# Attention steps of a small vision transformer: transposes behind the third projection, scores behind the product of attention and tokens

## What was changed

On TensorE the transposes of unit s-1 move from behind the second to behind the third projection. The scores of unit s+1 move from behind the output tiles to directly behind `attend`, and the three output tiles of an odd step are written as one call. On ScalarE the copy of the transposes moves behind the third projection's copy, and the fourth projection's copy stands behind the exponentials in every step, where in even steps from 2 on it stood ahead of them. VectorE and GpSimd are not touched.

```diff
 # TensorE
             def step(s, it=0):
                 if s + 1 < UNITS:
-                    project(s + 1, it, 0)
-                    project(s + 1, it, 1)
+                    for j in range(3):
+                        project(s + 1, it, j)
                 if 1 <= s <= UNITS:
                     attn_transpose(s, it)
-                if s + 1 < UNITS:
-                    project(s + 1, it, 2)
                 if s % 2 == 1 and s >= 3:
                     square_sums((s - 3) // 2, it)
                 if s + 1 < UNITS:
                     project(s + 1, it, 3)
                 if 1 <= s <= UNITS:
                     attend(s - 1, it)
+                if s <= 2:
+                    keep_busy(4, 6)
+                if s + 1 < UNITS:
+                    scores(s + 1, it)
                 if s >= 3:
                     if s % 2 == 1:
-                        output_tiles((s - 3) // 2, it, (0, 1))
+                        output_tiles((s - 3) // 2, it, (0, 1, 2))
                     else:
                         output_tiles((s - 4) // 2, it, (3, 4))
-                if s <= 2:
-                    keep_busy(4, 6)
-                if s >= 3 and s % 2 == 1:
-                    output_tiles((s - 3) // 2, it, (2,))
-                if s + 1 < UNITS:
-                    scores(s + 1, it)
                 if 1 <= s <= UNITS:
                     values(s - 1, it)
 # ScalarE
             def step(s, it=0):
                 if s + 1 < UNITS:
-                    proj_copy(s + 1, it, 0)
-                    proj_copy(s + 1, it, 1)
+                    for j in range(3):
+                        proj_copy(s + 1, it, j)
                 if 1 <= s <= UNITS:
                     attn_hi(s - 1, it)
-                if s + 1 < UNITS:
-                    proj_copy(s + 1, it, 2)
-                if s % 2 == 0 and s >= 1 and s + 1 < UNITS:
-                    proj_copy(s + 1, it, 3)
                 if 0 <= s < UNITS:
                     exponentials(s, it)
-                if (s == 0 or s % 2 == 1) and s + 1 < UNITS:
+                if s + 1 < UNITS:
                     proj_copy(s + 1, it, 3)
```

## The computation

```python
Q, K, V = proj(Wq), proj(Wk), proj(Wv)          # 8 heads, 256 wide each
Q1, Q2 = Q[..., :dh], Q[..., dh:]               # dh = 128
K1, K2 = K[..., :dh], K[..., dh:]
A1 = einsum('bhqd,bhkd->bhqk', Q1, K1) * scaling
A2 = einsum('bhqd,bhkd->bhqk', Q2, K2) * scaling
attn = softmax(A1) - lam * softmax(A2)
O = einsum('bhqk,bhkd->bhqd', attn, V)
O = O / sqrt(mean(O * O) + EPS) * rms_scale * (1 - LAMBDA_INIT)
h = layernorm(h + einsum('bne,de->bnd', O.reshape(B, N, -1), Wo))
```

## The kernel as it stood

| | |
|---|---|
| median of 3 runs | 328.09 us (327.13 to 329.49) |
| profiled execution, its own time | 328.35 us |
| profiled execution, span | 326.5 us |
| TensorE matmuls busy | 307.2 us, 94% |
| VectorE busy | 225.0 us, 69% |
| ScalarE busy | 162.5 us, 50% |
| GpSimd busy | 159.2 us, 49% |
| 60.0 to 80.1 us (two attention steps), TensorE busy | 20.08 of 20.10 us |
| mean granted TensorE clock | 0.97 |

### One profiled run, no edit

One profiled execution on the slowest core, in us unless ns is written; L12 is line 12 of the kernel. 1 busy time (PEld: TensorE's weight loads), 2 busy tenths in 40 slices (PEclk: granted clock), 3 DMA queues, 4 the chain that ended last, 5 costly groups with the idle time before them and its releaser, 6 DMA issues.

```text
span 326.5 us, 6637 instructions
## 1 busy us (share of the span) xinstructions
PE 307.2 (94%) x2286; PEld 293.5 (90%) x2286; DVE 225.0 (69%) x520; ACT 162.5 (50%) x360; POOL 159.2 (49%) x167
## 2 busy tenths in 40 slices
PE   7898989999999999999999999999678999999993
PEld 7888979999999999999999998988568999999982
DVE  2987686577565676656988757387656889885355
ACT  3852547656457564575545332224416677763220
POOL 2372427765667655667644845047400544443304
PEclk9999999999999999999999999789959999999998
DMA  7921895150602406032081000005301222220042
GB/s 243 312 101 53 229 301 208 49 219 2 262 6 77 190 0 265 0 104 98 2 337 50 0 22 13 2 16 193 88 28 33 68 65 70 78 69 32 34 161 72
DMA packets 17816, 33.88 MB, mean 104 GB/s; under 512 B 2780, under 2 KB 11548, under 8 KB 16764
## 3 DMA queue, kind: packets, MB, share of 16 engines
q1 hardware_dynamic: 16572, 30.24, 28.3%
q0 software_dynamic: 1216, 3.28, 2.9%
HBM read 26.94 MB, written 6.57 MB: 103 GB/s over the span
## 4 chain that ended last, share of the span: by engine, by line
PE 73%; DVE 12%; issue 5%; POOL 3%; ACT 3%; DMA 2%; SPq 1%; DVEq 0%; ACTq 0%; POOLq 0%
PE ps L412 17%; PE ps L414 14%; PE ps L413 14%; PE ps L820 6%; PE ps L543 6%; PE ps L514 4%; PE ps L566 3%; PE ps L422 2%; DMA region<-in_x 2%; PE ps L809 2%; PE ps L528 1%; PE ps L775 1%; ACT hh L917 1%; DVE hraw L1577 1%; DVE bns L1181 1%
## 5 line engine op out<-in xcount | busy, mean ns | idle before, releaser
L1847 POOL DMA_INDIRECT result_scratch<-yrow,slot x16 | 24.6, 1535 | 52.2 <-DVE yrow L1650 52.2
L412 PE MATMUL ps<-hT,qks 128*128 128x288 f32 x128 | 39.8, 311 | 0.0
L413 PE MATMUL ps<-hT,qks 128*128 128x288 f32 x128 | 37.7, 294 | 0.0
L414 PE MATMUL ps<-hT,qks 128*128 128x288 f32 x128 | 37.7, 294 | 0.0
L917 ACT ACTIVATE oT<-ps,cst 128x288 fp32r<-128x288 f32 x32 | 16.1, 502 | 43.1 <-PE ps L414 43.1
L917 ACT ACTIVATE qkT<-ps 128x288 f32<-128x288 f32 x64 | 26.1, 411 | 20.9 <-PE ps L414 20.9
L1763 POOL TENSOR_TENSOR prob<-prob,rsum 108x648 f32<-108x648 f32 x15 | 19.1, 1271 | 35.4 <-DVE rsum L1288 35.4
L1300 DVE SCALAR_TENSOR_TENSOR hx<-ps,rinv,hx 128x256 f32<-128x256 f32 (+1 forms) x40 | 19.2, 480 | 15.2 <-PE ps L414 11.2
L1615 DVE TENSOR_TENSOR weu<-we,weu 128x1408 fp32r<-128x1408 f32 x16 | 26.0, 1625 | 2.7 <-ACT weu L917 1.0
L412 PE MATMUL ps<-weu,xcol 128*128 128x352 f32 x64 | 25.3, 395 | 1.9 <-DVE xcol L1627 1.9
L1278 DVE TENSOR_REDUCE ssum<-prob 108x6 f32<-108x648 f32 x16 | 13.1, 821 | 16.4 <-ACT prob L971 16.4
(11 more groups left out here) (199 smaller groups left out, 970.8 us busy)
## 6 DMA issues: line engine op xcount, KB each, us to landing
we<-in_wexp SPq DMA_DIRECT2D x8, 1088.0 KB, 5.8
qk_raw<-in_wqk SPq DMA_DIRECT2D x8, 512.0 KB, 7.1
slot_scratch<-zero SPq DMA_DIRECT2D x1, 2064.0 KB, 10.5
xrow<-slot_scratch SPq DMA_DIRECT2D x16, 129.0 KB, 2.1
v_raw<-in_wv SPq DMA_DIRECT2D x8, 256.0 KB, 2.9
o_raw<-in_wo SPq DMA_DIRECT2D x8, 256.0 KB, 3.2
region<-in_x SPq DMA_DIRECT2D x4, 384.0 KB, 5.8
r<-in_w SPq DMA_DIRECT2D x5, 256.0 KB, 2.9
```

The source lines that it names most:

```text
L412: nc.tensor.matmul(o, lhs[0], rhs[0], start=first, stop=False)
L413: nc.tensor.matmul(o, lhs[0], rhs[1], start=False, stop=False)
L414: return nc.tensor.matmul(o, lhs[1], rhs[0], start=False, stop=last)
L1847: G.indirect_dma_start(ys_dram, bass.IndirectOffsetOnAxis(slot[:, j:j + 1], 0), yrow[:, j % 3, :], None, bounds_check=2 * TOK + SLOTS - 1) ...
```

## Forecast, written ahead of the run

TensorE was taken to bound the attention steps, so new waits add to the time: 328.1 + 7.0 (even steps) + 2.8 (odd steps) - 0.7 (step 1) = 337.2, rounded to 337.0 us, 8 times in 10 between 334.0 and 339.5.

## On the chip

New time over old: 1.031, so slower.

The changed kernel takes 337.32 us (median of 4 runs, 335.84 to 339.82) where the kernel before took 327.61 us (4 runs, 325.44 to 329.49). The ratio is 1.031, with a 95% interval of 1.022 to 1.040: slower by 9.7 us. Each time here is the median of all runs, and each ratio is taken over the fast ones alone, so the two can differ a little.

The account below looks back on a forecast made before the run.

Parts of the forecast that it names:

- a gain of 0.7 us in step 1: Transposes in step 1: a 0.8 us projection in front takes about 0.7 us of the 1.43 us wait for the attention matrix.
- a wait put on TensorE is paid in full: Attention steps, 60 to 160 us: TensorE is practically never idle, so whatever makes it wait is added to the time.
- 1.17 us were forecast for an even step: Even steps 4 to 14: tile 4, chain and values move back by the scores' slot, 1.17 us each, 7.0 us in six.
- 0.46 us were forecast for an odd step: Odd steps 3 to 13: values start near 148.69 instead of 148.23, tile 2 filling part; 0.46 us each, 2.8 us in six.
- The starting point of 328.1 us: Whole kernel: the time before the change, to which the forecast added 7.0 and 2.8 us and took off 0.7 us.
- The forecast's strongest rival: VectorE, row sums done earlier, takes tile additions and axT closer behind the tiles; slots fill, 327.4 us; chance within 1% 0.06.

## Afterwards

### Why the prediction was right

The forecast was 337.0 us, and the time is 337.32 us. The main cause is shown: the scores had filled TensorE's wait for VectorE's axT, and they were moved away from it. With the move of the scores alone the kernel took 337.14 us, with the rest of the change alone 327.14 us, beside 328.14 us of before. One term of the sum, a gain of 0.7 us in step 1, did not come, and that the total still lands so near is partly luck, as shown below.

**What bounds the kernel.** The forecast took it from TensorE being busy 20.08 of 20.10 us in a pair of attention steps that a wait put on TensorE is paid in full. That holds: with the same matmuls in it, the mean pair went from 20.13 to 21.67 us.

**Where the wait comes from.** TensorE's product with the values needs axT, the product of attention and tokens split into two parts, and VectorE forms its low part only after it has added output tile 4 (tile 1 in odd steps) to the tokens. That takes about 1.07 us from the tile's end, and the scores used to fill it. The change put the scores ahead of the tile; tile, chain and values moved back together. In the trace of after, the values start 1.06 us behind tile 4 with TensorE idle. Forming axT ahead of the additions, with the scores left where the change put them, and making GpSimd's subtraction wait for VectorE's so that the two did not collide, brought the kernel back to 327.83 us beside 327.88 us.

**Sizes.** 1.17 us were forecast for an even step: the wait grew from 0.17 to 1.31 us, so 1.14 us. 0.46 us were forecast for an odd step: it measured 0.42 us. By the figures that the forecast gives for it (end of tile 1, its shift, the time from there to axT: 146.56 + 1.09 + 0.97 = 148.62, beside 148.23 before) it would have been 0.39 us; 0.07 us of the 0.46 have no stated source. Six pairs were to cost 9.8 us; the mean pair grew by 1.54 us, which gives 9.2 us.

**What failed: the gain of 0.7 us in step 1.** The forecast said that a projection ahead of the transposes would fill most of a 1.43 us wait for the attention matrix. It did: the wait fell to 0.64 us, and the product with the tokens began at 44.78 us instead of 45.19, although the same work of VectorE a few microseconds earlier ran 0.38 us later in this execution (41.18 instead of 40.80). But the gain was given back within the step. Timeline of the kernel after:

```profile
45.30 0.83 DVE L1265 TENSOR_TENSOR prob<-masked,smax 108x648 f32<-108x648 f32 x1
...
46.16 0.74 ACT L967 ACTIVATE prob<-prob 108x648 f32<-108x648 f32 x1 [1.61 <-DVE prob L1265]
46.81 0.39 ACT L913 ACTIVATE qkT<-ps 128x288 f32<-128x288 f32 x1
...
47.26 1.15 PEld L514 LDWEIGHTS ps<-qkT 128*108 128x108 f32 x12 [0.27 <-ACT qkT L913]
...
48.16 0.81 DVE L1313 TENSOR_TENSOR axT<-ps,axT 128x288 fp32r<-128x288 f32 x2
...
48.73 0.19 PEld L412 LDWEIGHTS ps<-axT,vs 128*128 128x128 f32 x1 [0.33 <-issue]
```

In this early step the softmax of the next unit sets the pace: ScalarE waits 1.61 us for the subtraction, its copy holds up the scores by 0.27 us, and axT stands behind the row sum. The values began at 48.73 us, where they had begun at 48.43: with the 0.38 us taken off, 0.08 us earlier. The term should have been about 0.1 us.

**What was overlooked.** In step 13 VectorE splits expert weights ahead of its subtraction of the row maximum, so the exponentials are late, and ScalarE's copy of the fourth projection stands behind them, in this odd step before as after. The scores need that copy. In their old place, behind the output tiles, they came late enough; right behind the product with the tokens they waited for it, once. Timeline of the kernel after:

```profile
173.78 1.29 PE L514 MATMUL ps<-qkT 128*108 128x108 f32 x12 [0.50 <-ACT qkT L913]
```

The same 0.50 us stand in the kernel with the scores' move alone, and no such wait in the one with the rest of the change alone, so it belongs to the scores' move and not to ScalarE's new order. With the 9.2 us of the pairs it makes 9.7 us of the 9.85 us by which the stretch from step 3 to the last transposes grew.

**Where luck came in.** The terms of the forecast, for even steps, odd steps and step 1, come to 9.1 us (7.0 + 2.8 - 0.7), and the kernel lost 9.7 us. The pairs were put 0.6 us too high, step 13 was left out (0.5 us too low), and step 1 was credited with some 0.6 us too much. The starting point of 328.1 us was 0.5 us above the later median of 327.61 us, and the sum of 337.2 us was rounded to 337.0. Each of these is small, and they partly cancel.

**The other side.** The forecast's strongest rival was that VectorE, with its row sums done earlier, would follow the tiles more closely. It doesn't: its time from the end of the tile to axT is a chain of its own work. In the kernel with the scores back in their place and the rest of the change kept, VectorE's idle time ahead of the additions between 60 and 165 us grew from 12.1 to 16.2 us, while the values of an even step waited 0.17 us as before.

### What to carry to other kernels

Work that stands on one engine between two of its steps, of which the second needs what another engine makes from the first, hides the other engine's latency. Before such filler is moved, read how long the chain behind it takes (here 1.07 us, nearly the length of the filler) and what in the other engine's in-order list stands ahead of what is waited for; an operation handed over earlier is worth nothing if its reader takes it up in its old turn. And a wait that is filled early in a pipeline gains only if the next wait downstream doesn't depend on something else.

### What the runs showed of the hardware

With axT formed ahead of the tile additions, and the scores in their new place, VectorE's subtraction of two SBUF operands took 3.81 us. It began 0.15 us into the first of three GpSimd operations in a row (80.55 to 83.82), and ended 0.69 us after the last. Where no GpSimd operation ran beside it, in step 1 of the changed kernel, it took 0.83 us. With GpSimd made to wait after the first of the three, it took 1.35 us and ended 0.69 us after that first one.

In the changed kernel the subtraction began 0.39 us into the first GpSimd operation, took 1.12 us, and again ended 0.69 us after that operation. There GpSimd's second operation took 1.86 us, instead of 1.26 with the early start:

```profile
81.63 0.82 POOL L1763 TENSOR_TENSOR sqs<-sq 128x288 f32<-128x288 f32 x1 [0.78 <-ACT sq L981]
...
82.02 1.12 DVE L1265 TENSOR_TENSOR prob<-masked,smax 108x648 f32<-108x648 f32 x1
...
82.41 1.86 POOL L1713 TENSOR_TENSOR vs<-v_raw,vs 128x512 fp32r<-128x512 f32 x1
```

So two starts a quarter of a microsecond apart came out with the other engine paying. It was not chance within the kernel with axT first: of the odd steps, the four in which the subtraction began 0.15 to 0.16 us into the first operation took 3.8 us, and the one in which it began 0.39 us into it (step 3) took 1.11 us. In step 15, begun 0.17 us into the first of two operations, it took 2.55 us and ended 0.69 us after the second. A cast of VectorE, begun 0.16 us in, took 3.27 us in step 13; begun 0.39 us in, in the kernel before, it took 0.57 us. Why VectorE got in between the operations in one case and not in the other, no run here shows. Between the kernel with axT first and the same kernel with GpSimd's wait lie 5.7 us (333.57 and 327.83 us).

The Trainium skill's page "SBUF — State Buffer", section "Who interferes with whom", says that a VectorE instruction with two SBUF inputs contends with a GpSimd instruction that reads SBUF, and calls the port pair that they share an exclusive lock. The trace agrees that the two engines keep each other out: the subtraction ended 0.69 us after a GpSimd operation in each of the three kernels. It shows one thing more: with the early start the blocked subtraction did not get in between GpSimd's operations, but waited through all three.
